# A block's second low half moved behind the last addition, with a split wait, a new ScalarE order and fewer filler matmuls

## The chip, the core and the metric

The kernel runs on one core of one Trainium2 chip. The metric is the time in microseconds of one execution on the device. A core has engines that each work through their own instructions in order and wait for one another by semaphores: TensorE (matrix multiplications, PE in the profile), VectorE (DVE), ScalarE (ACT), GpSimd (POOL), and SyncE (SP), which issues the transfers.

## The reference, cut to what matters

The input has 16 images of 256 channels and 56x56 pixels. Two layers follow each other.

```python
def _gn(v, G=32, eps=1e-5): ...          # group normalisation: 32 groups of 8 channels

# layer 0: an involution. Per pixel, 9 weights for each of 16 groups of channels
t = relu(batchnorm(einsum('bchw,oc->bohw', _gn(x), w1)))         # 256 -> 64
weight = einsum('bchw,oc->bohw', t, w2) + b2                     # 64 -> 9 * 16
x = x + (weight * patches(_gn(x))).sum(over the 9 taps)
# layer 1: a 3x3 convolution 256 -> 256 with binary weights: scale * sign(weights)
x = x + conv3x3(_gn(x), scale * sign(weights))
```

## The kernel before, in words

The channels lie on 128 partitions in two halves (`t` = 0, 1). An image is worked in 7 blocks of 8 rows (`NB`), numbered `b`, or `g` over all images. Each engine's program is a `step(im)` for an image `im.n` with a loop over `j` = 0 to 6, and all engines run the same steps. Images 0, 1, 14 and 15 are written out; 2 to 13 run in a loop with two images in its body.

**Layer 0 of block g.** PE computes the hidden units (`hidden`, L974), ACT turns them into `T` (L512, L516) and DVE their low part (`low_activations`, L766). PE makes three weight tiles (`weight_tile`, L985), each of which ACT copies (`high`, WH, L523) and DVE completes (`low_rows`, WZ, L773). PE spreads each row of three taps over the partitions (`broadcast`, L1000). DVE multiplies: row 0 (`products`, L738), row 1 (L740, L742), row 2 (L745), the ninth tap (`last_product`, L753), and adds the last term (`final_term`, L759). POOL adds the products up (L436). The next block's row 0 of `broadcast` overwrites the bank from which `final_term` reads, and so waits for it (`last_ready`).

**Layer 1 of image n-1** runs in the same steps. When the statistics are there, each block b is split into a high f16 part and a rest: ACT writes the normalised values of half t into a bank of PSUM (`split`, L534) and, with t = 0, the high part of both halves (L540); DVE subtracts (`low_half`, HL, L781) and counts up `low_ready`. The bank is the same for both halves, so ACT's next `split` waits for the `low_half` before it. PE convolves block b two steps later (`convolve`, L1019): 72 matmuls, in order of output half `o` and then of input half t: the first 18 read t = 0, the next 18 t = 1, and so again for the second output half. DVE adds the result (`residual`, L788). The convolution reads one row beyond the block, so block b needs the halves of block b + 1.

**Where the halves are made.** Step 1 makes block 0 and the first half of block 1, and at its very end the second half of block 1; steps 2 to 6 make block j, its second half ahead of `last_product`.

**Image 0** (`early_step`) has no convolution beside it. PE helps with the additions (`add_products`, L1044), ACT moves their sum (`early_sum`, L555), and short matmuls whose result nobody reads (`keep_clock`, L1051) stand at three places of each step. ACT prepares the signs of the convolution's weights (`signs`, L548, L550).

**Statistics.** ACT sums each image's input in 8 pieces (`x_piece`, two instructions each, L465) a step or more ahead of their use, and the 7 blocks after layer 0 (`x1_piece`, L465). DVE, PE, DVE, ACT (`root`, L560) and DVE make scale and bias of them (L680 to L708). In image 1 this chain for image 0 stands in the open, since no convolution runs beside it yet.

## Time and profile before

| | us |
|---|---|
| median of 3 runs | 2061.02 (2060.6 to 2063.66) |
| the profiled execution | 2066.16 |
| its span, first to last instruction | 2064.4 |
| TensorE busy, of the span | 1985.4 (96%) |
| VectorE busy | 1811.7 (88%) |
| GpSimd busy | 1673.3 (81%) |
| ScalarE busy | 1241.9 (60%) |

The mean granted clock of TensorE was 0.987 of full speed. Image 0 takes the span from about 25 to 130 us, image 1 from 130 to about 288 us with the first convolutions from 167 us, each further image some 122 us, and the last convolution ends the span. A share of 96% says that TensorE's program is nearly the whole time; what an edit can win is in the remaining idle time and in TensorE's own work. In the lists of instructions below, a bracket at the end of a row is the engine's idle time before it and the instruction that ended it, and "x8" counts instructions: a matmul of f32 counts as two.

### The profile page before, as it was taken

Reading aid. Unit: us, or ns where it says so; the run is one execution under the profiler, and the core shown is the slowest. Engines: PE = TensorE matmul, PEld = TensorE weight load, DVE = VectorE, ACT = ScalarE, POOL = GpSimd, SP = SyncE. Lnnn points to the kernel's source line nnn. Section 1 sums busy time; section 2 is a strip of 40 time slices with the busy share of each in tenths; the row PEclk is TensorE's granted clock in tenths of the full one; section 3 lists DMA queues with packets and bytes.
Section 4 is the critical chain, followed back from the end, with each engine's and each line's share of the span. In section 5 each row is a group of like instructions: output and inputs, shape, how many; then the busy total and the mean of one; then the engine's idle time right before and its main releaser. Section 6 shows DMA issues by size and latency. Waiting matters only on the chain.

```text
span 2064.4 us, 33210 instructions
## 1 busy us (share of the span) xinstructions
PE 1985.4 (96%) x10910; PEld 978.0 (47%) x10910; DVE 1811.7 (88%) x2101; ACT 1241.9 (60%) x2120; POOL 1673.3 (81%) x795
## 2 busy tenths in 40 slices
PE   7968999999999999999999999999999999999999
PEld 4533444444444444444444444444444444444455
DVE  6888989888898989989898999988899998899866
ACT  6767565665756657565665757566565665755431
POOL 3688888888888888888888888888888888888861
PEclk9988999999999999999999999999999999999999
DMA  4100202002020110202002020200202011000001
GB/s 179 63 1 10 90 28 90 28 28 92 28 90 27 56 63 28 90 21 88 29 27 90 28 91 28 90 28 28 92 28 90 27 42 75 26 27 30 28 36 54
DMA packets 36162, 108.08 MB, mean 52 GB/s; under 512 B 2960, under 2 KB 30704, under 8 KB 31984
## 3 DMA queue, kind: packets, MB, share of 16 engines
q1 hardware_dynamic: 35952, 105.55, 13.3%
q8 instruction: 99, 1.62, 0.3%
q14 instruction: 111, 0.91, 0.1%
HBM read 54.16 MB, written 51.38 MB: 51 GB/s over the span
## 4 chain that ended last, share of the span: by engine, by line
PE 71%; ACT 7%; DVE 7%; issue 6%; POOL 1%; ACTq 0%; DVEq 0%; POOLq 0%
PE PS L1019 56%; ACT JUNK_X L465 5%; PE PS L985 5%; PE PS L1000 4%; PE PS L974 3%; PE PS L1160 3%; DVE HL L781 1%; ACT PS L534 1%; DVE PROD L740 1%; DVE WZ L773 1%; DVE PROD L759 1%; DVE PS L753 1%; ACT HL L540 1%; DVE PROD L742 0%; ACT WH L523 0%
## 5 line engine op out<-in xcount | busy, mean ns | idle before, releaser
L1019 PE MATMUL PS<-HL,CW 128*128 128x456 f16 (+1 forms) x7560 | 1552.6, 355 | 15.2 <-DVE HL L781 15.2
L436 POOL TENSOR_TENSOR X<-X,PROD 128x912 f32<-128x912 f32 x630 | 1337.9, 2124 | 92.5 <-POOL X L436 49.3
L1019 PEld LDWEIGHTS PS<-HL,CW 128*128 128x128 f16 x7560 | 710.6, 97 | 739.3 <-issue 98.3
L523 ACT ACTIVATE WH<-PS,B,MASK 96x456 f16<-96x456 f32 x336 | 243.8, 726 | 335.2 <-PE PS L985 334.0
L465 ACT ACTIVATE JUNK_X<-X 128x784 f16<-128x784 f32 (+1 forms) x464 | 411.0, 888 | 15.2 <-POOL X L436 10.5
L738 DVE TENSOR_TENSOR PROD<-PS,XN 128x2736 f32<-128x2736 f32 x112 | 336.6, 3006 | 54.5 <-PE PS L1000 47.4
L436 POOL TENSOR_TENSOR X<-PROD 128x912 f32<-128x912 f32 x105 | 223.5, 2128 | 179.9 <-DVE PROD L738 179.9
L745 DVE TENSOR_TENSOR PROD<-PS,XN 128x1824 f32<-128x1824 f32 x112 | 230.3, 2056 | 68.1 <-PE PS L1000 54.5
L512 ACT ACTIVATE T<-PS,BNF 64x228 f16<-64x228 f32 x224 | 120.3, 537 | 269.9 <-PE PS L974 266.8
L773 DVE SCALAR_TENSOR_TENSOR WZ<-PS,B,WH 96x456 f16<-96x456 f32 x336 | 228.5, 680 | 26.2 <-ACT WH L523 25.9
L740 DVE TENSOR_TENSOR PROD<-PS,XN 128x1824 f32<-128x1824 f32 x112 | 229.5, 2049 | 7.5 <-PE PS L1000 4.6
L985 PE MATMUL PS<-T,W 128*96 128x456 f16 x672 | 189.8, 364 | 8.1 <-DVE WZ L773 5.0
L534 ACT ACTIVATE PS<-X,NORM_UP 128x448 f32<-128x448 f32 x210 | 150.8, 718 | 71.1 <-DVE HL L781 53.3
L1000 PE MATMUL PS<-WZ,SEL 32*128 32x456 f16 x1008 | 125.1, 364 | 37.0 <-DVE PROD L759 20.8
L781 DVE TENSOR_TENSOR HL<-PS,HL 128x448 f16<-128x448 f32 x210 | 129.9, 618 | 26.5 <-ACT PS L534 26.5
L788 DVE SCALAR_TENSOR_TENSOR X<-PS,CSC,X 128x448 f32<-128x448 f32 x210 | 142.4, 678 | 10.2 <-PE PS L1019 6.5
L742 DVE SCALAR_TENSOR_TENSOR PROD<-PS,BACK,XN 128x912 f32<-128x912 f32 x112 | 129.5, 1156 | 0.0
L502 ACT ACTIVATE XN<-X,NORM_UP 128x896 f32<-128x896 f32 x112 | 125.8, 1124 | 1.5 <-DVE NORM_UP L708 1.5
L759 DVE SCALAR_TENSOR_TENSOR PROD<-PS,BACK,PROD 128x912 f32<-128x912 f32 x105 | 122.6, 1168 | 3.7
L540 ACT ACTIVATE HL<-X,NORM_UP 128x896 f16<-128x896 f32 x105 | 118.2, 1126 | 0.0
L974 PE MATMUL PS<-XN,W 128*64 128x228 f32 x896 | 113.4, 374 | 4.4 <-DVE GRP L688 3.3
L753 DVE TENSOR_TENSOR PS<-PS,XN 128x912 f32<-128x912 f32 x105 | 116.3, 1107 | 0.5
(81 smaller groups left out, 980.3 us busy)
## 6 DMA issues: line engine op xcount, KB each, us to landing
out_dram<-X SPq DMA_DIRECT2D x111, 448.0 KB, 2.9
X<-x_dram SPq DMA_DIRECT2D x30, 1568.0 KB, 9.8
X<-x_dram SPq DMA_DIRECT2D x4, 784.0 KB, 6.9
X<-conv_w_dram SPq DMA_DIRECT2D x1, 2304.0 KB, 11.9
out_dram<-X SPq DMA_DIRECT2D x2, 224.0 KB, 1.9
X<-w2t_dram SPq DMA_DIRECT2D x1, 144.0 KB, 7.1
SEL<-sel_dram SPq DMA_DIRECT2D x1, 72.0 KB, 6.5
GAVG<-group_avg_dram SPq DMA_DIRECT2D x1, 64.0 KB, 8.1
```

What stands on the lines that cost most here:

```text
L436: pool.tensor_tensor(acc, PROD[:, 0, :, :] if i == 1 else acc, PROD[:, k, :, :], ALU.add).then_inc(added, 2 if i == 1 else 1)
L465: act.activation(junk, src, func, accum_out=PART[:, kind, h, piece:piece + 1]).then_inc(sums_ready[kind], 1)
L523: act.activation(WH[:, buf, :], PS[0:TPT * WROWS, WTILE, 0:WIDE], ACT.Identity, bias=B2[:, 2, i:i + 1], scale=MASK[:, :]).then_inc(high_re ...
L534: act.activation(pixels_of_one(PS[:, UP, 0:WIDE]), pixels_of_one(X1[:, parity, t, wide_of(b)]), ACT.Identity, bias=bias, scale=scale).then ...
L738: dve.tensor_tensor(PROD[:, 0:3, :, :], weights(0, 3), shifted(j, 0, 3), ALU.mult).then_inc(prod_done, 3)
L740: dve.tensor_tensor(PROD[:, 3:6:2, :, :], weights(3, 2, 2), shifted(j, 3, 2, 2), ALU.mult).then_inc(prod_done, 2)
L745: dve.tensor_tensor(PROD[:, 6:8, :, :], weights(6, 2), shifted(j, 6, 2), ALU.mult).then_inc(prod_done, 2)
L773: dve.scalar_tensor_tensor(out=WZ[:, buf, i, :], in0=PS[0:TPT * WROWS, WTILE, 0:WIDE], scalar=B2[:, 1, i:i + 1], in1=WH[:, (buf + i) % 2, ...
L974: ins = pe.matmul(PS[units(half), HID, 0:PART_WIDE], W1[:, t, :], XN[:, t, inner(b)][:, columns(half)], start=t == 0, stop=t == KT - 1)
L985: ins = pe.matmul(PS[0:TPT * WROWS, WTILE, 0:WIDE], W2[:, h, TPT * WROWS * i:TPT * WROWS * (i + 1)], T[:, buf, :], start=h == 0, stop=h == 1)
L1000: ins = pe.matmul(PS[:, BCAST + r, 0:WIDE], SEL[rows, r, :], WZ[rows, buf, row, :], start=True, stop=True)
L1019: ins = pe.matmul(PS[:, CONV + o, rows], CW[:, t, k, P * o:P * (o + 1)], HL[:, h, t, tap_of(b, k)][:, rows], start=first, stop=last)
```

## The change

It has four parts.

1. **VectorE.** In steps 1 to 6 the half that stood ahead of `last_product` stands behind `final_term` (the first half of block 1 in step 1, the second half of block j after it). The second half of block 1 moves from the end of step 1 to step 2, behind row 0 of the products.
2. **TensorE's wait.** A convolution waited at its first matmul for both halves of the next block. Now it waits there for the half t = 0, and at its 19th matmul for the half t = 1.
3. **ScalarE.** In image 0 the input pieces stand around the first `high` of the next block, and `signs` behind the second, ahead of `early_sum`. In image 1 the pieces move to the end of steps 0 to 3, two in each; before, they stood ahead of the second `high`, as 3, 1, 2 and 2.
4. **TensorE in image 0.** The four filler matmuls at the end of steps 0 to 5 go; those at the two other places stay.

```diff
@@ ScalarE, early_step
                 normalise(*norm_block(im, j))
-                if j < SIGN_PARTS:
-                    signs(j)
+                if j < 4:
+                    x_piece(im.n + 1, 1 - im.parity, 2 * j)
                 high(g, 0, buf)
+                if j < 4:
+                    x_piece(im.n + 1, 1 - im.parity, 2 * j + 1)
                 if j >= 1:
                     x1_piece(im.n, im.parity, j - 1)
                 if j == 4:
                     root(0, im.n + 1)
                 high(g, 1, (buf + 1) % 2)
+                if j < SIGN_PARTS:
+                    signs(j)
                 early_sum(j, im.parity, j)
-                if j < 4:
-                    for piece in (2 * j, 2 * j + 1):
-                        x_piece(im.n + 1, 1 - im.parity, piece)
@@ ScalarE, step
-                    if j < 5 and im.after:
+                    if j < 5 and im.after and not second:
                         for piece in ((0,1,2),(3,),(4,5),(6,7),())[j]:
                             x_piece(im.n + 1, 1 - im.parity, piece)
...
                     if j == 0 and im.before:
                         root(1, im.n - 1)
+                    if j < 4 and second:
+                        for piece in (2 * j, 2 * j + 1):
+                            x_piece(im.n + 1, 1 - im.parity, piece)
@@ VectorE, step
                         products(g, parity, j, 0)
+                    if j == 2 and im.before:
+                        low_half(n - 1, 1, 1)
...
                         products(g, parity, j, 2)
-                    if j >= 1 and im.before:
-                        low_half(n - 1, j, 0 if j == 1 else 1)
                     if im.here:
                         last_product(g, j)
                         if not early(g):
                             final_term(g, parity, PROD[:, SUMS - 1, :, :], LAST_TAP)
+                    if j >= 1 and im.before:
+                        low_half(n - 1, j, 0 if j == 1 else 1)
...
                         low_rows(next_g, 1, buf)
-                    if j == 1 and im.before:
-                        low_half(n - 1, 1, 1)
@@ TensorE, convolve
-                    if first and o == 0:
-                        pe.wait_ge(low_ready, (n * NB + min(b + 1, NB - 1) + 1) * KT)
+                    if o == 0 and (k, h) == tile_order[0][1:]:
+                        pe.wait_ge(low_ready, (n * NB + min(b + 1, NB - 1)) * KT + t + 1)
@@ TensorE, early_step
                 add_products(g, 3, 4)
-                if j < NB - 1:
-                    keep_clock(4)
-                else:
+                if j == NB - 1:
                     sum_weights()
```

VectorE's row from row 2 of the products in step 1 to the low activations in step 2, before (HL is a low half, WZ `low_rows`, T `low_activations`):

```order
L745 TENSOR_TENSOR PROD<-PS,XN 128x1824
L781 TENSOR_TENSOR HL<-PS,HL 128x8x56
L753 TENSOR_TENSOR PS<-PS,XN 128x2x456
L759 SCALAR_TENSOR_TENSOR PROD<-PS,BACK,PROD 128x912
L773 SCALAR_TENSOR_TENSOR WZ<-PS,B,WH 96x456
L781 TENSOR_TENSOR HL<-PS,HL 128x8x56
L738 TENSOR_TENSOR PROD<-PS,XN 128x2736
L766 SCALAR_TENSOR_TENSOR T<-T,PS 64x228 x2
```

The same stretch of VectorE in the changed kernel (its lines are four higher):

```order
L749 TENSOR_TENSOR PROD<-PS,XN 128x1824
L757 TENSOR_TENSOR PS<-PS,XN 128x2x456
L763 SCALAR_TENSOR_TENSOR PROD<-PS,BACK,PROD 128x912
L785 TENSOR_TENSOR HL<-PS,HL 128x8x56
L777 SCALAR_TENSOR_TENSOR WZ<-PS,B,WH 96x456
L742 TENSOR_TENSOR PROD<-PS,XN 128x2736
L785 TENSOR_TENSOR HL<-PS,HL 128x8x56
L770 SCALAR_TENSOR_TENSOR T<-T,PS 64x228 x2
```

The final term is one instruction nearer to the front, and the second half of block 1 now stands behind row 0 of the next block's products. The count of instructions is the same.

ScalarE's row in image 1, from the first `high` of step 0 to the hidden units of step 1, before (128x896 is a piece of layer 0's result, 128x784 one of the next input):

```order
L523 ACTIVATE WH<-PS,B,MASK 96x456
L465 ACTIVATE JUNK_X,PART<-X 128x896 x2
L465 ACTIVATE JUNK_X,PART<-X 128x784 x6
L523 ACTIVATE WH<-PS,B,MASK 96x456
L560 ACTIVATE SD<-VAR 128x1
L512 ACTIVATE T<-PS,BNF 64x228 x2
```

The same stretch of ScalarE in the changed kernel:

```order
L523 ACTIVATE WH<-PS,B,MASK 96x456
L465 ACTIVATE JUNK_X,PART<-X 128x896 x2
L523 ACTIVATE WH<-PS,B,MASK 96x456
L560 ACTIVATE SD<-VAR 128x1
L465 ACTIVATE JUNK_X,PART<-X 128x784 x4
L512 ACTIVATE T<-PS,BNF 64x228 x2
```

The input pieces, two in place of three, stand behind the second `high` and the root.

## Rows read from the trace of the kernel before

**Rows 1.** The page, part 1: busy time, share, instructions of TensorE.

```profile
PE 1985.4 (96%) x10910; PEld 978.0 (47%) x10910; DVE 1811.7 (88%) x2101; ACT 1241.9 (60%) x2120; POOL 1673.3 (81%) x795
```

**Rows 2.** TensorE's waits, whole span: for whom, total us, times, longest.

```profile
PE PS L1000 <- DVE PROD L759: 20.8, 29, 5.8
PE PS L1019 <- DVE HL L781: 15.2, 14, 1.2
```

**Rows 3.** TensorE in image 0, in time: start us, us, instruction, count, idle.

```profile
56.14 0.37 PE L1000 MATMUL PS<-WZ,SEL 32*128 32x456 f16 x3
59.88 0.37 PE L1000 MATMUL PS<-WZ,SEL 32*128 32x456 f16 x3 [1.04 <-DVE PROD L738]
...
69.99 1.05 PE L1051 MATMUL PS<-GAVG 128*128 128x128 f32 x8
70.98 0.37 PE L1000 MATMUL PS<-WZ,SEL 32*128 32x456 f16 x3
...
115.81 0.37 PE L1000 MATMUL PS<-WZ,SEL 32*128 32x456 f16 x3
...
129.47 0.50 PE L1029 MATMUL PS<-ONES,X 128*128 128x1 f32 x4
129.91 0.37 PE L1000 MATMUL PS<-WZ,SEL 32*128 32x456 f16 x3
```

**Rows 4.** VectorE in image 0: the ninth tap of the block before 56.14 us.

```profile
53.63 1.10 DVE L753 TENSOR_TENSOR X<-PS,XN 128x912 f32<-128x912 f32 x1
```

**Rows 5.** By stretches: length, busy us (count) of each engine, granted clock, DMA.

```profile
36.00:60.00 24.00, 21.80 (x116) 13.19 (x114) 18.46 (x14) 17.58 (x33) 11.96 (x6) 1.00 0.00 1
410.00:415.00 5.00, 3.37 (x18) 1.54 (x19) 3.79 (x4) 3.66 (x8) 2.98 (x2) 0.78 0.01 3
```

**Rows 6.** ScalarE at the turn from step 0 to 1 of image 1.

```profile
141.42 0.84 ACT L465 ACTIVATE JUNK_X<-X 128x784 f16<-128x784 f32 x1
...
146.46 0.71 ACT L523 ACTIVATE WH<-PS,B,MASK 96x456 f16<-96x456 f32 x1
...
149.85 1.10 ACT L512 ACTIVATE T<-PS,BNF 64x228 f16<-64x228 f32 x2 [0.96 <-PE PS L974]
```

**Rows 7.** VectorE at the same turn.

```profile
147.21 0.69 DVE L773 SCALAR_TENSOR_TENSOR WZ<-PS,B,WH 96x456 f16<-96x456 f32 x1 [3.70 <-ACT WH L523]
...
152.84 0.79 DVE L766 SCALAR_TENSOR_TENSOR T<-T,PS 64x228 f16<-64x228 f16 x2
```

**Rows 8.** TensorE in image 1: the first convolution of the kernel.

```profile
167.37 2.25 PE L1019 MATMUL PS<-HL,CW 128*128 128x456 f16 x6 [0.26 <-DVE HL L781]
```

**Rows 9.** TensorE in step 2 of image 4, an image with the clock kept.

```profile
535.15 0.37 PE L1000 MATMUL PS<-WZ,SEL 32*128 32x456 f16 x3 [0.66 <-DVE PROD L759]
...
537.60 1.24 PE L1019 MATMUL PS<-HL,CW 128*128 128x456 f16 x6 [1.15 <-DVE HL L781]
...
543.14 0.55 PE L985 MATMUL PS<-T,W 128*96 128x456 f16 x2
...
553.40 0.37 PE L1000 MATMUL PS<-WZ,SEL 32*128 32x456 f16 x3 [0.33 <-DVE PROD L759]
```

**Rows 10.** ScalarE there: the second `high` of step 1.

```profile
535.48 0.71 ACT L523 ACTIVATE WH<-PS,B,MASK 96x456 f16<-96x456 f32 x1
```

**Rows 11.** VectorE there, from step 1 into step 2.

```profile
532.16 0.63 DVE L781 TENSOR_TENSOR HL<-PS,HL 128x448 f16<-128x448 f32 x1
...
533.84 1.17 DVE L759 SCALAR_TENSOR_TENSOR PROD<-PS,BACK,PROD 128x912 f32<-128x912 f32 x1
536.22 0.69 DVE L773 SCALAR_TENSOR_TENSOR WZ<-PS,B,WH 96x456 f16<-96x456 f32 x1 [1.21 <-ACT WH L523]
...
541.83 0.68 DVE L773 SCALAR_TENSOR_TENSOR WZ<-PS,B,WH 96x456 f16<-96x456 f32 x1
```

**Rows 12.** TensorE in step 2 of image 3, an image in which the clock fell.

```profile
412.93 2.27 PE L1019 MATMUL PS<-HL,CW 128*128 128x456 f16 x6 [1.15 <-DVE HL L781]
...
430.61 0.37 PE L1000 MATMUL PS<-WZ,SEL 32*128 32x456 f16 x3 [0.61 <-DVE PROD L759]
```

## The prediction

> **What bounds the kernel now.** I read the page's first part, then TensorE's waits over the whole span, then the engines' instructions in time at three places: image 0, the first steps of image 1, and the turn from step 1 to step 2 of the later images. TensorE is busy for 96% of the span [rows 1]: its own program is the time, and every wait or instruction taken from it on this path comes off the end. The waits [rows 2] name two things that the change touches: the broadcast of a new block waits for the final term (20.8 us in 29 times) and a convolution waits for a low half (15.2 us in 14 times, that is once in each of the images 1 to 14).
>
> The two waits stand together. In image 4 the broadcast of step 2 waits 0.66 us, the convolution after it 1.15 us, and one step later the broadcast 0.33 us [rows 9]. The 13 images 2 to 14 repeat this; in nine of them step 2 takes some 18.3 us. In the other four (images 3, 7, 11 and 14) the first six convolution matmuls take 2 to 2.3 us in place of 1.24 [rows 9, 12]: the engine has gone to its lower level, 1.2 GHz for 2.4, right behind the two idle times, and the stretch shows a granted clock of 0.78 [rows 5]. From that convolution to the next step's broadcast it is 430.61 - 412.93 = 17.68 us against 553.40 - 537.60 = 15.80, so a fall costs 1.9 us.
>
> **The change part by part: the images 2 to 14.** VectorE is ordered as before but for the low half, which starts 0.54 us ahead of its successor (532.16 to the ninth tap at 532.70). Without it in front, the final term starts at 533.30 and ends at 534.47 [rows 11], and the broadcast's wait shrinks from 0.66 to 0.12. The first half of block 1 follows at 534.4 and is done at 535.0; TensorE comes to the convolution at about 535.9 (broadcast and hidden units take 1.3 us) and no longer waits for the second half. So TensorE is 0.54 + 1.15 = 1.69 us ahead.
>
> It doesn't keep that. What comes next on VectorE hangs on ScalarE's second `high` at 535.48 [rows 10]: `low_rows` can't start before 536.22, row 0 of the products follows 0.62 us later, at 536.84, and the second half of block 1, which stood between the two, now stands behind it. So everything from the low activations on stays where it was, and `low_rows` of the third tile still runs from 541.83 to 542.51 [rows 11]. TensorE waits for this one at the weight tile that ran at 543.14 [rows 9] and now can't run before 542.6. I also expect about 0.2 us at the broadcast of row 1 (row 0 of the products ends at 539.84) and 0.3 us at the 19th matmul (the second half ends near 540.5); both lie inside what the weight tile waits anyway. The lead is cut to 543.14 - 542.6 = 0.54 us. At the next broadcast the 0.33 (or 0.61) us go too, as the final term of step 2 now ends about 0.55 us earlier and TensorE gets there later relative to it. An ordinary image gains 0.54 + 0.33 = 0.87 us; bounds are 0.33 and 0.66 + 1.15 + 0.33 = 2.14. I take 0.9, nine times: 8 us.
>
> In the four images with a fall the two idle times that precede it, 0.66 and 1.15 us within 3 us, give way to 0.1, 0.2, 0.3 and 0.6 us spread over 8. A single idle time of 1.04 us in every block of image 0 [rows 3] left the granted clock at 1.00 [rows 5]. So I expect no fall: 1.9 + 0.9 = 2.8 us each, four times: 11 us (bounds 3.6 and 16). Image 15, which has no input pieces, gains the 0.5 us of the earlier final term, an estimate. Steps 3 to 6 have no TensorE wait to win. Sum for the images 2 to 15: 20 us.
>
> **Image 0.** TensorE sets the step: its work and one wait of 1.04 us for row 0 of the products make 70.98 - 56.14 = 14.84 us [rows 3]. Four fillers at the end take 70.98 - 69.99 = 0.99 us. The next broadcast also waits for VectorE's ninth tap, which ends 54.73 - 56.14 = 1.4 us ahead of it [rows 3, 4]; so 0.99 us can be taken with 0.4 to spare. The last step shows the same: it has no such fillers but the weights' sum (0.44 us) and took 129.91 - 115.81 = 14.10 us. That is 14.10 - 0.44 = 13.66 without either, where 14.84 - 0.99 leaves 13.85; the other 0.19 is found in the steps in which the input pieces stood ahead of the hidden units, and the new order of ScalarE should return it, four times. ScalarE is busy for 17.58 of 24 us there [rows 5], which is 10.9 us of a step of 14.84, and fits into 13.7. Sum: 6 x 0.99 + 4 x 0.19 = 6.7 us (bounds: 0, if VectorE or ScalarE becomes late by what TensorE saves, and 7; below nothing is the slower rival).
>
> **Image 1.** Here VectorE and ScalarE set the time, not TensorE. Six instructions of input pieces hold ScalarE from 141.42 to 146.46 [rows 6], and VectorE waits 3.70 us for the `high` behind them [rows 7]. Gone, `low_rows` runs at 143.5, and the chain of the statistics 3.7 us earlier. Then the root comes 1.5 to 1.8 us behind it, at about 145.3 and four piece instructions behind it (4 x 0.84 = 3.4 us), the hidden units are taken up at 148.8 and done 1.6 later [rows 6], and the low activations start at about 150.4 instead of 152.84 [rows 7]: 2.4 us are left. At the end of step 1 the final term is 0.54 earlier, as above, and the first convolution, which starts at 167.37 [rows 8], loses its 0.26 too: 3.2 us (bounds 0 and 4.5; less if the pieces at the end of steps 1 to 3 make ScalarE late for the hidden units).
>
> **Sum.** 20 + 6.7 + 3.2 = 30 us. The profiled execution took 2066.2, so its like would take 2036. The median of the runs is 2061.0, 5.1 lower; 2061.0 - 30 = 2031. Part of the 5 us may be falls of the clock that the runs had fewer of, and what they didn't have can't be saved. I predict between the two: 2033 us.
>
> **A rule against it.** The Trainium skill, TensorE: Matmul & The Clock Gate, section "A second HAM failure mode: psum-queue depth-cycling", tells of a kernel in which frequent micro-idles between groups of matmuls made the clock swing, each swing with its price. By that rule four small waits in place of two larger ones would be no cure, and the sum would be that of the first rival. The trace agrees that short idles can bring it down (4 images of 13), but not that number alone does.
>
> **The rivals.**
> - *The falls stay.* Four images still fall, from the waits that remain at the row 1 broadcast, the 19th matmul and the weight tile. For it: falls come in only 4 of 13 images with equal waits, so their cause is not fully in the waits. Against it: 1.04 us alone did nothing in image 0. 4 x 1.9 = 7.6 us less: 2041.
> - *ScalarE's new order gives nothing.* Pieces and `signs` ahead of `early_sum` delay POOL and with it VectorE's ninth tap, which waits for POOL; image 0 keeps its 14.8 us, and image 1 its chain. 6.7 + 3.2 us less: 2043. Against it: 10.9 us of work in 13.7.
> - *Slower: image 0 loses the clock.* Without the fillers TensorE goes to 1.2 GHz in image 0 and stays there. Convolution matmuls took 2.27 / 1.24 = 1.83 times as long there [rows 9, 12], so the 12.6 us of work in a step (13.7 less the wait of 1.04) become 23 and the step is 9.4 us longer than the 13.7. All six steps: 56 us, 2089. It decides from 30 / 9.4, a little over three slow steps. Against it: the fillers that go stand between busy matmuls with no idle time behind them, and the last step without them kept its speed.
> - *No new wait at all.* VectorE is no limit, and ordinary images gain 2.1 us: 13 x 1.2 = 16 us more, 2017.
>
> **How the numbers follow.** Forecast 0.60, the falls stay 0.17, ScalarE's order 0.12, clock lost 0.05, no new wait 0.03, and 0.03 for no change of any size. The range 2026 to 2044 takes in the first three, and the 5 us between profile and median. A difference under 0.2% (4 us) can't be told from none. Faster 0.91, same 0.03, slower 0.06.
>
> **What the profile after would show.** The waits for HL and for the final term fall from 15 and 21 us to a few; a new wait of TensorE's weight tile for `low_rows` of some 0.6 us in step 2 of each image; six convolution matmuls always near 1.24 us from image 2 on; steps of image 0 of 13.7 us at clock 1.00; the first convolution 10 us earlier, near 157.5. Wrong would be steps of image 0 above 14.5, a clock under 1.00 there, or a convolution in step 2 at half speed.

## The result, and the profile after

The changed kernel takes 2035.84 us (median of 4 runs, 2033.95 to 2037.14) against 2062.34 us (2060.6 to 2065.49) for the kernel before on the same chip: a ratio of 0.9873, with a 95% interval of 0.9859 to 0.9886. That is 26.5 us faster. The profiled executions differ by more: 2066.16 before, 2033.95 after, 32.2 us apart, and their spans 2064.4 and 2032.1. The predicted time was 2033 us in a range of 2026 to 2044. Over the two occasions on which the kernel before ran 19 times each its median was 2064.15 and 2064.5 us; against those the gain is some 28.5 us.

The page after, part 1:

```profile
PE 1974.3 (97%) x10862; PEld 966.0 (48%) x10862; DVE 1814.4 (89%) x2101; ACT 1241.7 (61%) x2120; POOL 1672.7 (82%) x795
```

TensorE's waits after, over the whole span (for whom: total us, times, longest):

```profile
PE PS L989 <- DVE WZ L777: 13.4, 16, 3.1
PE PS L1004 <- DVE PROD L742: 10.1, 9, 1.9
PE PS L1004 <- DVE PROD L763: 7.4, 13, 5.4
...
PE PS L1023 <- DVE HL L785: 2.0, 12, 0.2
```

Against [rows 2] (the lines of the changed kernel are four higher): the wait for the final term went from 20.8 us in 29 times to 7.4 in 13, and 5.4 of the 7.4 are one wait in image 1. The wait for a low half went from 15.2 us to 2.0. What grew is the weight tile's wait for `low_rows` (WZ), from 5.0 us in 3 times to 13.4 in 16. TensorE has 48 instructions fewer, the fillers of 6 steps as pairs [rows 1].

TensorE in step 2 of image 4 after, in time (start us, us, instruction, count, idle before and who ended it):

```profile
520.05 0.37 PE L1004 MATMUL PS<-WZ,SEL 32*128 32x456 f16 x3 [0.17 <-DVE PROD L763]
520.35 0.99 PE L978 MATMUL PS<-XN,W 128*64 128x228 f32 x8
521.28 1.24 PE L1023 MATMUL PS<-HL,CW 128*128 128x456 f16 x6
...
525.27 0.37 PE L1004 MATMUL PS<-WZ,SEL 32*128 32x456 f16 x3
525.80 1.58 PE L1023 MATMUL PS<-HL,CW 128*128 128x456 f16 x8 [0.16 <-DVE HL L785]
527.94 0.59 PE L989 MATMUL PS<-T,W 128*96 128x456 f16 x2 [0.56 <-DVE WZ L777]
...
537.84 0.37 PE L1004 MATMUL PS<-WZ,SEL 32*128 32x456 f16 x3
```

The reader is to lay this beside [rows 9]. The waits of 0.66, 1.15 and 0.33 us are gone; 0.17, 0.16 and 0.56 have come. Step 2 takes 537.84 - 520.05 = 17.79 us where it took 18.25.

Where the new waits come from is on VectorE, in the same stretch:

```profile
518.74 1.17 DVE L763 SCALAR_TENSOR_TENSOR PROD<-PS,BACK,PROD 128x912 f32<-128x912 f32 x1
519.82 0.62 DVE L785 TENSOR_TENSOR HL<-PS,HL 128x448 f16<-128x448 f32 x1
521.61 0.69 DVE L777 SCALAR_TENSOR_TENSOR WZ<-PS,B,WH 96x456 f16<-96x456 f32 x1 [1.17 <-ACT WH L523]
522.22 2.99 DVE L742 TENSOR_TENSOR PROD<-PS,XN 128x2736 f32<-128x2736 f32 x1
525.13 0.61 DVE L785 TENSOR_TENSOR HL<-PS,HL 128x448 f16<-128x448 f32 x1
```

VectorE has its final term and the first half of block 1 done early and then stands idle for 1.17 us, until ScalarE's second `high` (520.86 to 521.57) is there. The 0.61 us of the second half were not saved: it now stands behind row 0 of the products and delays what follows there.

Image 0, TensorE's second broadcast (row 1 of the taps) in four of the steps:

```profile
57.44 0.37 PE L1004 MATMUL PS<-WZ,SEL 32*128 32x456 f16 x3 [1.04 <-DVE PROD L742]
...
71.19 0.37 PE L1004 MATMUL PS<-WZ,SEL 32*128 32x456 f16 x3 [1.04 <-DVE PROD L742]
84.95 0.37 PE L1004 MATMUL PS<-WZ,SEL 32*128 32x456 f16 x3 [1.04 <-DVE PROD L742]
99.77 0.37 PE L1004 MATMUL PS<-WZ,SEL 32*128 32x456 f16 x3 [1.88 <-DVE PROD L742]
```

A step is now 71.19 - 57.44 = 13.75 us where it was 14.84 [rows 3]. Step 5 (the steps count from 0) has a wait of 1.88 us, where the kernel before had 1.47, and from 84.95 to 99.77 it is 14.8 us. The first broadcast of image 1 comes at 123.88, 6.0 us earlier than before [rows 3], 0.3 of it from the start of the span; the first convolution of the kernel starts at 158.01 with no wait, 9.4 us earlier than in [rows 8].

The first six convolution matmuls of step 2 take 1.24 us in every image from image 2 on. The images 3, 7, 11 and 14, in which the clock fell before [rows 12], are like the others; here image 3:

```profile
399.63 1.24 PE L1023 MATMUL PS<-HL,CW 128*128 128x456 f16 x6
```

### The profile page after: what moved, and what is told of

Read it like the earlier page. It is cut to its first block, busy times and chain, and to the rows that moved or that the text cites. A ratio compares the mean times of both kernels' runs of the same rounds, so it can differ in the third digit from the quotient of the medians.

```text
span 2032.1 us, 33186 instructions
## 1 busy us (share of the span) xinstructions
PE 1974.3 (97%) x10862; PEld 966.0 (48%) x10862; DVE 1814.4 (89%) x2101; ACT 1241.7 (61%) x2120; POOL 1672.7 (82%) x795
## 3 DMA queue, kind: packets, MB, share of 16 engines
q1 hardware_dynamic: 35952, 105.55, 13.5%
## 4 chain that ended last, share of the span: by engine, by line
PE 79%; DVE 9%; issue 7%; ACT 3%; POOL 0%; DMA 0%; SPq 0%; DVEq 0%; ACTq 0%; POOLq 0%
PE PS L1023 60%; PE PS L989 5%; PE PS L1004 4%; PE PS L978 4%; PE PS L1162 3%; PE PS L1048 3%; ACT JUNK_X L465 2%; DVE WZ L777 1%; DVE PROD L742 1%; DVE PROD L744 1%; DVE HL L785 1%; DVE T L770 1%; ACT PS L534 1%; DVE PROD L746 1%; DVE X L792 1%
## 5 line engine op out<-in xcount | busy, mean ns | idle before, releaser
L777 DVE SCALAR_TENSOR_TENSOR WZ<-PS,B,WH 96x456 f16<-96x456 f32 x336 | 228.2, 679 | 21.7 <-ACT WH L523 21.3
L989 PE MATMUL PS<-T,W 128*96 128x456 f16 x672 | 189.1, 363 | 16.1 <-DVE WZ L777 13.4
L989 PEld LDWEIGHTS PS<-T,W 128*96 128x96 f16 x672 | 76.6, 123 | 81.6 <-DVE WZ L777 22.6
## 6 DMA issues: line engine op xcount, KB each, us to landing
X<-conv_w_dram SPq DMA_DIRECT2D x1, 2304.0 KB, 11.9
```

What stands on the lines that cost most here:

```text
L777: dve.scalar_tensor_tensor(out=WZ[:, buf, i, :], in0=PS[0:TPT * WROWS, WTILE, 0:WIDE], scalar=B2[:, 1, i:i + 1], in1=WH[:, (buf + i) % 2, ...
L989: ins = pe.matmul(PS[0:TPT * WROWS, WTILE, 0:WIDE], W2[:, h, TPT * WROWS * i:TPT * WROWS * (i + 1)], T[:, buf, :], start=h == 0, stop=h == 1)
```

## Experiments

The names in brackets are those by which the expectations speak of the kernels. Unless a text says otherwise, each kernel is the kernel before with the edit shown. Where several kernels ran with one kernel before, its time is the median of that occasion.

### One: only the fillers (e1_fillers)

```diff
@@ TensorE, early_step
-                if j < NB - 1:
-                    keep_clock(4)
-                else:
+                if j == NB - 1:
                     sum_weights()
```

> The kernel before without the four filler matmuls at the end of steps 0 to 5 of image 0, nothing else. Theory (TensorE sets these steps and the fillers are on its path): each step loses 0.99 us, 14.84 to 13.85, all at a granted clock of 1.00; the first broadcast of image 1 comes 5.5 to 6 us earlier, and the time falls by 6 us, a ratio near 0.997. Rival (VectorE or ScalarE becomes late by as much): steps stay above 14.5, no change. Rival (the clock falls without them): some steps take over 20 us at a clock under 1.00, and the time grows.

Measured: 2062.47 us against 2064.15, ratio 0.9995 (0.9985 to 1.0006). No gain that could be told from none. TensorE in one step of image 0:

```profile
55.24 0.37 PE L1000 MATMUL PS<-WZ,SEL 32*128 32x456 f16 x3
...
62.96 0.56 PE L985 MATMUL PS<-T,W 128*96 128x456 f16 x2 [0.35 <-DVE WZ L773]
...
66.00 0.37 PE L1000 MATMUL PS<-WZ,SEL 32*128 32x456 f16 x3 [0.28 <-DVE PROD L742]
66.51 0.59 PE L985 MATMUL PS<-T,W 128*96 128x456 f16 x2
...
70.09 0.37 PE L1000 MATMUL PS<-WZ,SEL 32*128 32x456 f16 x3
```

ScalarE in the same step:

```profile
55.35 1.02 ACT L555 ACTIVATE X<-PS,BACK 128x912 f32<-128x912 f32 x1 [2.33 <-PE PS L1044]
56.27 0.85 ACT L465 ACTIVATE JUNK_X<-X 128x784 f16<-128x784 f32 x1
...
59.63 1.09 ACT L512 ACTIVATE T<-PS,BNF 64x228 f16<-64x228 f32 x2
```

And VectorE:

```profile
61.30 0.80 DVE L766 SCALAR_TENSOR_TENSOR T<-T,PS 64x228 f16<-64x228 f16 x2 [2.46 <-ACT PS L516]
```

The four fillers are gone from this step and it still takes 70.09 - 55.24 = 14.85 us. A second loop holds it, and it goes through ScalarE: `early_sum` (L555) at 55.35, four instructions of input pieces behind it, only then the hidden units at 59.63, VectorE's low activations, for which it waited 2.46 us, at 61.30, by way of `low_rows` TensorE's weight tile at 66.51, the last additions, and the next `early_sum` at 70.19. In the kernel before, with its fillers, `early_sum` starts at 55.35 and 70.19 too, and the weight tile between them is this one:

```profile
66.51 0.59 PE L985 MATMUL PS<-T,W 128*96 128x456 f16 x2
```

So the second loop was 14.84 us long there as well, and the fillers, which stand behind the last additions, lay beside it.

The image as a whole has two more differences. Step 0 takes 14.73 us where it took 15.82. In step 5 the wait for row 0 of the products grows from 1.47 to 2.06 us and the clock falls behind it (eight matmuls of f32 take 5.02 us for 3.33), so the step takes 16.47 us where it took 15.07. Without this fall the fillers alone would have been worth about 1 us, an estimate from the times of these two steps and the 1.7 us of the fall.

### Two and three: only ScalarE's order in image 0, and both together (e6_early, e7_both)

```diff
@@ ScalarE, early_step
-                if j < SIGN_PARTS:
-                    signs(j)
+                if j < 4:
+                    x_piece(im.n + 1, 1 - im.parity, 2 * j)
                 high(g, 0, buf)
+                if j < 4:
+                    x_piece(im.n + 1, 1 - im.parity, 2 * j + 1)
...
                 high(g, 1, (buf + 1) % 2)
+                if j < SIGN_PARTS:
+                    signs(j)
                 early_sum(j, im.parity, j)
-                if j < 4:
-                    for piece in (2 * j, 2 * j + 1):
-                        x_piece(im.n + 1, 1 - im.parity, piece)
```

> The kernel before with ScalarE's new order in image 0 alone; all fillers stay. After the run with the fillers alone removed (steps of image 0 still 14.84 us) the theory is that two loops set these steps together: TensorE's work with its fillers, and early_sum, four input pieces, hidden units, low activations and back to early_sum. Taking one away leaves the other. Expected: steps 0 to 4 at 14.7 to 14.75 us, in all 0.5 us or less, no measurable change. Rival (ScalarE's order was the whole bound): steps at 13.8, 6 us less.

Measured: 2064.19 against 2064.5, ratio 0.9997 (0.9987 to 1.0007). In the trace a step is 70.20 - 55.56 = 14.64 us, so the 0.19 us of the prediction are there. Image 0 is 1.1 us shorter in all, where 0.5 or less were expected, and this is too small to be told from none. With ScalarE's loop out of the way and the fillers in place, 14.64 us is also the length of TensorE's own loop: in the kernel before it was the shorter of the two.

The same order together with the first experiment's edit:

> The kernel before with ScalarE's new order in image 0 and without the four fillers at the end of its steps; images 1 to 15 as before. Theory of two loops: only together do they give way. Steps of 13.75 us, first broadcast of image 1 near 123.9, 5.5 to 6 us less than before (ratio near 0.997). Rival (the two add up as predicted, 6 x 0.99 from the fillers and 0.76 from the order): the same sum here, but then the fillers alone should have brought 5.9.

Measured: 2058.78 us against 2064.5, ratio 0.9972 (0.996 to 0.9984), 5.7 us. TensorE in image 0 and at the start of image 1:

```profile
54.14 0.37 PE L1001 MATMUL PS<-WZ,SEL 32*128 32x456 f16 x3
...
67.89 0.37 PE L1001 MATMUL PS<-WZ,SEL 32*128 32x456 f16 x3
...
124.32 0.37 PE L1001 MATMUL PS<-WZ,SEL 32*128 32x456 f16 x3
```

The step is 13.75 us, and image 1 begins 129.91 - 124.32 = 5.6 us earlier. What follows: neither the fillers nor ScalarE's order bring anything alone that the medians could show (about 1 us each by the traces), the two together 5.7 us. Neither edit has a price of its own.

### Four: only the split wait (e2_split)

```diff
@@ TensorE, convolve
-                    if first and o == 0:
-                        pe.wait_ge(low_ready, (n * NB + min(b + 1, NB - 1) + 1) * KT)
+                    if o == 0 and (k, h) == tile_order[0][1:]:
+                        pe.wait_ge(low_ready, (n * NB + min(b + 1, NB - 1)) * KT + t + 1)
```

> The kernel before with TensorE's wait split alone; VectorE makes the halves where it did. Theory (VectorE's chain behind the second high sets step 2): the 1.15 us wait of the convolution goes in all images, but about 0.6 us come back at the weight tile that waits for low_rows of the third tile, and the broadcast of step 2 still waits 0.66. An ordinary image gains some 0.55 us. Whether the falls of the clock in 4 of 13 images go is what the run tells: if it takes both idle times together, there are none and the time falls by about 7 + 7.6 = 15 us; if one of 0.66 is enough, they stay and it is about 7 us. Rival (no new wait): 1.15 us in each ordinary image, 15 us without a fall's share.

Measured: 2052.27 us, ratio 0.9944 (0.9928 to 0.9961), 11.9 us. TensorE in step 2 of image 4:

```profile
530.95 0.37 PE L1000 MATMUL PS<-WZ,SEL 32*128 32x456 f16 x3 [0.66 <-DVE PROD L759]
...
538.36 0.59 PE L985 MATMUL PS<-T,W 128*96 128x456 f16 x2 [0.26 <-DVE WZ L773]
...
548.67 0.37 PE L1000 MATMUL PS<-WZ,SEL 32*128 32x456 f16 x3 [0.33 <-DVE PROD L759]
```

The 0.66 us at the broadcast stand as before, the 1.15 us at the convolution are gone, and the clock falls in none of the images 2 to 14. So 0.66 us in this place, without the 1.15, did not lower the clock in any of 13 images. Step 2 takes 17.72 us here, for 18.25 before: the 0.5 us that were expected. By the spans the gain is 2064.4 - 2050.3 = 14.1 us, near the 15 of the expectation; the medians show 11.9.

### Five: the split wait and VectorE's order (e3_images)

The fourth's edit and the three moves of `low_half` in the diff above, with ScalarE and image 0 as before.

> The kernel before with the split wait and VectorE's new order, but ScalarE and the fillers as before. Theory: the images 2 to 15 as in the changed kernel, image 0 as before, image 1 only the 0.5 to 0.8 us of the earlier final term. First broadcast of image 1 near 129.9, six convolution matmuls of step 2 at 1.24 us in all images from 2 on, a weight tile's wait of 0.56. Time 18 to 21 us down if the falls were the runs' own share too, 12 to 15 if the runs before had fewer falls than the profiled one. Against the split alone VectorE's order brings 4 to 7 us more.

Measured: 2043.12 us, ratio 0.9895 (0.9878 to 0.9911), 21.0 us. TensorE's waits in step 2 of image 4:

```profile
529.50 0.37 PE L1000 MATMUL PS<-WZ,SEL 32*128 32x456 f16 x3 [0.17 <-DVE PROD L759]
...
535.25 1.58 PE L1019 MATMUL PS<-HL,CW 128*128 128x456 f16 x8 [0.16 <-DVE HL L781]
...
537.38 0.59 PE L985 MATMUL PS<-T,W 128*96 128x456 f16 x2 [0.56 <-DVE WZ L773]
```

These are the three waits of the changed kernel, and there is no fall. VectorE's order is worth 21.0 - 11.9 = 9.1 us on top of the split wait, more than the 4 to 7 that were expected.

### Six: only ScalarE's order in image 1 (e4_second)

```diff
@@ ScalarE, step
-                    if j < 5 and im.after:
+                    if j < 5 and im.after and not second:
...
+                    if j < 4 and second:
+                        for piece in (2 * j, 2 * j + 1):
+                            x_piece(im.n + 1, 1 - im.parity, piece)
```

> The kernel before with ScalarE's new order in image 1 alone (two input pieces at the end of each of steps 0 to 3). Theory: low_rows at the turn of step 0 waits under 1 us in place of 3.7, the low activations of step 1 come 2.4 us earlier and not 3.7, since four pieces now stand ahead of the hidden units; the first convolution starts 2.4 to 3 us earlier, and the time falls by as much (ratio 0.9985 to 0.999, hardly clear of what can be measured; the trace tells). Rival (the pieces only move the wait): the first convolution within 0.5 us of 167.4.

Measured: 2061.41 us, ratio 0.9984 (0.9975 to 0.9994), 2.7 us.

```profile
151.79 0.96 PE L988 MATMUL PS<-T,W 128*96 128x456 f16 x2 [3.08 <-DVE WZ L776]
...
162.10 0.56 PE L1003 MATMUL PS<-WZ,SEL 32*128 32x456 f16 x3 [5.77 <-DVE PROD L762]
```

The broadcast before the first convolution runs at 162.10, where the kernel before had it at 164.82: 2.7 us. The first convolution follows without a wait at 164.32, 3.1 us earlier than in [rows 8]; 0.1 of it is from before image 1.

The parts add up: 21.0 (five) + 5.7 (three) + 2.7 (six) = 29.4 us, against 26.5 measured for the whole (by its interval 23.5 to 29.1) and 29.8 when it was measured again (experiment twelve). The sum of the parts can't be told from the whole.

### Seven: the changed kernel with the old single wait (e5_onewait)

```diff
@@ TensorE, convolve
-                    if o == 0 and (k, h) == tile_order[0][1:]:
-                        pe.wait_ge(low_ready, (n * NB + min(b + 1, NB - 1)) * KT + t + 1)
+                    if first and o == 0:
+                        pe.wait_ge(low_ready, (n * NB + min(b + 1, NB - 1) + 1) * KT)
```

> The changed kernel with TensorE's old single wait for both halves. Theory (the split is what lets the second half of block 1 be made late): the first convolution of step 2 waits until that half is done behind row 0 of the products, some 4.5 us in each of the images 2 to 14; an image grows by 3 to 4 us, and with falls of the clock behind the long idle time by up to 6: 2085 to 2110. Rival (the order alone brings the gain): near 2036.

Measured: 2108.25 us, ratio 1.0216. In image 4:

```profile
538.84 2.27 PE L1023 MATMUL PS<-HL,CW 128*128 128x456 f16 x6 [4.53 <-DVE HL L785]
```

With the second half of block 1 behind row 0 of the products, a convolution that waits for both halves stands still for 4.53 us and then runs at the lower level (2.27 us for six matmuls). Step 2 takes 22.85 us. Compared with the changed kernel that is 72.4 us for 14 such steps, 5.2 each. VectorE's new order is only good with the split wait.

### Eight: an input piece out of step 1 (v2_pieces)

The changed kernel, where the new wait of 0.56 us hangs on ScalarE's second `high`. In the images 2 to 14 the fourth piece moves from step 1 to step 0:

```diff
@@ ScalarE, step
-                        for piece in ((0,1,2),(3,),(4,5),(6,7),())[j]:
+                        for piece in ((0,1,2,3),(),(4,5),(6,7),())[j]:
```

> The changed kernel, with the fourth input piece of images 2 to 13 made in step 0 in place of step 1 (0,1,2,3 / none / 4,5 / 6,7). Theory: what is left of the waits in step 2 hangs on ScalarE's second high of step 1, which that piece delays by 1.7 us. Without it low_rows, row 0 of the products, the second half of block 1 and low_rows of the third tile come 0.6 to 1.2 us earlier; TensorE's waits of 0.17, 0.17 and 0.56 us in step 2 go, 0.9 us in each of 13 images: 10 to 12 us less, near 2025. Rival (VectorE is full there and sets the time itself): under 3 us.

Measured: 2019.64 us (2018.86 to 2020.98), ratio to the kernel before 0.9786 (0.9768 to 0.9804); 16.2 us below the changed kernel, and the fastest kernel of this study. TensorE in step 2 of image 4:

```profile
519.12 0.37 PE L1004 MATMUL PS<-WZ,SEL 32*128 32x456 f16 x3 [0.16 <-DVE PROD L763]
...
524.47 1.58 PE L1023 MATMUL PS<-HL,CW 128*128 128x456 f16 x8
525.89 0.55 PE L989 MATMUL PS<-T,W 128*96 128x456 f16 x2
...
535.75 0.37 PE L1004 MATMUL PS<-WZ,SEL 32*128 32x456 f16 x3
```

The waits at the convolution and at the weight tile are gone, and step 2 takes 16.63 us for 17.79. Thirteen images with 1.16 us make 15.1 us; the two profiled spans differ by 2032.1 - 2018.6 = 13.5, as this one began its image 0 0.6 us later and took 0.9 us longer in step 2 of image 1, where the clock came back later. The gain was expected at 10 to 12. The term that was short is the image's: 0.9 us expected, 1.16 won, of which 0.56 and 0.16 are the two waits and the rest is short idle time between instructions; the 0.16 us at the broadcast stayed.

### Nine and ten: fewer fillers in image 0 (v3_keep4, e8_nofill)

The eighth kernel, first without the three fillers ahead of the third broadcast:

```diff
@@ TensorE, early_step
-                keep_clock(3)
                 broadcast(g, buf, 2)
```

> The version with the moved fourth piece, and in image 0 also without the three fillers ahead of the third broadcast; only the four behind the weight tile stay. They take 0.76 us of TensorE in each of 7 steps. Theory (TensorE's work is now the longest loop of image 0): steps of 13.0 us, 5 us less than with them. Rival (the loop over early_sum, POOL's additions, the statistics' pieces and the second high, which had about 0.4 us to spare, takes over): steps of 13.3 to 13.5, 2 to 3 us less. The granted clock should stay 1.00, as the idle times do not grow.

Measured: 2041.97 us (2034.29 to 2043.66), ratio 0.9879 (0.9854 to 0.9903): 22 us slower than the eighth, where some us faster were expected. Image 0 doesn't explain it; image 1 starts within 0.3 us of where it did. In its first steps image 0 is shorter (13.1 us each), but step 5 has a wait of 2.77 us and the clock falls behind it. TensorE's waits have one new row, of a line that no edit of this study touched:

```profile
PE PS L978 <- issue: 11.4, 5, 2.5
```

The first of these five in time, at the start of image 4:

```profile
484.95 0.37 PE L1004 MATMUL PS<-WZ,SEL 32*128 32x456 f16 x3 [0.51 <-issue]
485.25 0.61 PE L978 MATMUL PS<-XN,W 128*64 128x228 f32 x4
488.30 0.61 PE L978 MATMUL PS<-XN,W 128*64 128x228 f32 x4 [2.44 <-issue]
488.84 1.84 PE L1023 MATMUL PS<-HL,CW 128*128 128x456 f16 x6
```

In the middle of the eight matmuls of the hidden units, which wait for nothing between the fourth and the fifth, TensorE stands still for 2.44 us ("issue": nothing that the trace shows released it), and behind it the clock falls. It happens five times, at 488.30, 732.48, 976.41, 1220.82 and 1466.35, each time just behind the jump back of the loop over pairs of images. The five steps take 21.69, 20.78, 21.42, 22.90 and 21.35 us, where the same step without such a wait takes 17.36: 21.3 us more, 11.4 of waits and the rest, 2.0 us each, at the lower clock.

Then without the other four fillers too:

```diff
@@ TensorE, early_step
-                keep_clock(4)
                 broadcast(g, buf, 1)
```

> As the one before, and without the four fillers behind the weight tile too: no filler is left in the steps of image 0. They stand ahead of a wait for row 0 of the products, so that wait grows from 1.04 to 2.0 us in each step, and nothing else is shorter. Theory (fillers there serve the clock alone, and a single wait of 2 us can bring it down): some steps show L1048's first eight matmuls at 5 us in place of 3.3 and a granted clock under 1.00; each such fall costs 1.5 to 2 us; with falls in two to five steps 3 to 8 us more than with the fillers. Rival (a single idle of 2 us is harmless, as 1.88 was in one step of the changed kernel): the same time within 1 us.

Measured: 2022.32 us, ratio 0.9794 (0.9778 to 0.9811), 2.7 us above the eighth kernel, a difference within the two intervals; image 1 starts 3.4 us later (127.81 for 124.39). The five waits in the loop are gone again, and the images 2 to 14 have no fall. The price is in image 0, here in step 5:

```profile
101.82 0.37 PE L1004 MATMUL PS<-WZ,SEL 32*128 32x456 f16 x3 [3.66 <-DVE PROD L742]
102.12 5.03 PE L1048 MATMUL PS<-PROD,X 128*128 128x456 f32 x8
```

Eight matmuls that take 3.33 us at the higher level take 5.03 behind this wait.

### Eleven: the removed fillers, put back in another place (v4_moved)

The ninth kernel had 21 fillers fewer than the eighth ahead of the loop, and the tenth 49. So the code of the loop stood at another place in the program in each. The ninth kernel with 21 fillers in image 1:

```diff
@@ TensorE, step
+                    if j == 1 and isinstance(n, int) and n == 1:
+                        keep_clock(21)
                     if im.here:
                         broadcast(g, buf, 0)
```

> v3_keep4 with its removed number of fillers put back elsewhere: 21 fillers (42 records) stand in image 1 ahead of the first broadcast of step 1, where TensorE was idle for 5.37 us, so that everything behind them, the loop over pairs of images too, stands again as many instructions from the program's start as in v2_pieces. Images 0, 1 and 2 to 13 compute what v3_keep4 does. In v3_keep4 TensorE stood still once in each turn of the loop (five times 1.90 to 2.47 us, between the fourth and the fifth matmul of `hidden` behind the first broadcast, released by nothing that the trace shows), and the clock fell behind it. Theory A (the place of the loop's instructions in the program decides: the next piece of the instruction stream comes too late behind the loop's jump): these five waits are gone, only the 0.2 to 0.7 us ahead of the broadcast stay, no fall behind them, and the time is v2_pieces' 2019.6 within 4 us (2016 to 2023): image 0 as in v3_keep4 (which reached image 1 0.3 us later than v2_pieces), fillers of 5.5 us at the higher clock or 8 us at the lower against 5.4 us of idle time, and from 0 to 2 us back because the matmuls behind them find the higher clock. Theory B (the shorter image 0 itself, its 2.77 us wait and its fall of the clock, or some state that it leaves, brings the waits): image 0 is as in v3_keep4, the five waits and falls stay, 2038 to 2044. If neither, the waits sit in another place of the loop, 2025 to 2045.

Measured: 2024.25 us (2024.06 to 2025.55), ratio 0.9813 (0.9795 to 0.983). From TensorE's waits:

```profile
PE PS L1004 <- issue: 0.5, 2, 0.3
```

That is all that is left of waits named issue. TensorE in image 1, where the fillers stand:

```profile
139.06 6.46 PE L1055 MATMUL PS<-GAVG 128*128 128x128 f32 x42
145.45 0.37 PE L1004 MATMUL PS<-WZ,SEL 32*128 32x456 f16 x3
```

The five waits at L978 are gone with their falls, and what was taken out of image 0 is still out. So the place of the loop in the program decided, not image 0 itself: theory A. The time lies 1.3 us above the band that I gave, because the fillers did not come to stand ahead of the 5.37 us wait, but one step earlier, where TensorE had only 0.92 us to spare, and held image 1 up by 161.78 - 156.60 = 5.2 us.

The Trainium skill, Advanced Engine Details and Errata, section "ISA Cache", gives TensorE 128 KB for its instructions, in lines of 16 KB that hold 256 instructions each. The five waits would fit code that has to be loaded again behind a jump, but this is an argument: no run here shows that a line was missing, or which.

### Twelve: the changed kernel once more (after_again)

> The changed kernel once more, for its ratio on the chip of these runs and for a second trace. Theory (the spread of the kernel before, 2058.6 to 2067.8 over its runs, is the number of falls of the clock in step 2; the changed kernel has none there): its runs lie within 3 us of each other, the trace shows six convolution matmuls at 1.24 us in step 2 of every image from 2 on, and the ratio is 0.986 to 0.988, about 28 us against a kernel before at 2064. Rival (falls are in it too, other runs would show them): a trace with steps 2 at 2 us for six.

Measured: 2035.66 us (2034.12 to 2036.41) against 2065.49, ratio 0.9855 (0.9839 to 0.9872), 29.8 us, with no fall in step 2 of any image from image 2 on. Its runs lie within 2.3 us, those of the kernel before over the whole study between 2058.6 and 2067.8. But image 0 differs from the first trace:

```profile
99.99 0.37 PE L1004 MATMUL PS<-WZ,SEL 32*128 32x456 f16 x3 [1.88 <-DVE PROD L742]
100.29 5.00 PE L1048 MATMUL PS<-PROD,X 128*128 128x456 f32 x8
```

Behind the same wait of 1.88 us the eight matmuls take 5.00 us for 3.33: here the clock fell, the granted clock is 0.88 from 98 to 112 us, and step 5 takes 16.27 us where it took 14.59. So the changed kernel can lose the clock in one step of image 0, which costs 1.7 us.

## Why the prediction was right, and where it was not

**Ordinary images.** 0.54 + 0.33 = 0.87 us were worked out and 0.9 taken. From image 4 to image 5 the distance went from 122.11 to 121.04 us: 1.07. The path was as told: 0.17 us left at the broadcast (0.12 expected), 0.16 at the 19th matmul (0.3), 0.56 at the weight tile (0.6). Of what the term lacked, 0.12 us lie in step 3 (17.31 before, 17.19 after), in which the prediction saw nothing to win. And the odd images won more: their step 2 took 18.53 us before, since the next broadcast waited 0.61 us in place of 0.33, and takes the same 17.79 after. So the term was 1.07 us in an even and 1.35 in an odd image, where 0.9 was taken; over 13 images that is about 4 us too little.

**Falls of the clock.** The step said that four falls go, at 1.9 us each beyond the ordinary gain. They went in the changed kernel, and experiments four and five had none either. Their size was taken too large: 17.68 us of image 3, with a wait of 0.61 at its end, were laid beside 15.80 of image 4, with 0.33. Against images of its own kind a step 2 with a fall is 20.12 - 18.53 = 1.6 us longer, so the four were worth some 6.5 us and not 7.6. That this and the ordinary term were off in opposite directions is luck.

Which idle time brought the falls is shown in part. Experiment four took the 1.15 us away and left the 0.66: no falls. That 1.15 us alone would not have done it was not tested in this place; for it speaks that the single waits in image 0 of the kernel before, of 1.04 us and of 1.47 (at 104.90), had no fall behind them. The first rival, falls that stay, did not happen. Small waits close together, of which the Trainium skill's "TensorE: Matmul & The Clock Gate", section "A second HAM failure mode: psum-queue depth-cycling", warns, are there in every image, and the granted clock was 1.00 from 515 to 545 us.

**The sum for images 2 to 15.** Up to the start of step 2 of image 2 (image 2 itself begins at 253.53 us in the kernel before, and not near 288, where image 1 was said to end) the changed kernel is 288.37 - 277.36 = 11.0 us ahead, in the whole span 32.3: 21.3 us for the rest, and 0.5 of the 11.0 are image 2's too. That is 21.8 where 20 were expected.

**Image 0: the sum nearly held, its working failed.** "6 x 0.99 + 4 x 0.19" gave each edit a price: 5.9 us for the fillers, 0.8 for ScalarE's order. By itself the first brought nothing that could be measured (experiment one, steps of 14.85 us). The steps that failed are "TensorE sets the step" and "The next broadcast also waits for VectorE's ninth tap, which ends 54.73 - 56.14 = 1.4 us ahead of it [rows 3, 4]; so 0.99 us can be taken with 0.4 to spare": they looked at one of two loops. The other, from `early_sum` over four instructions of input pieces to the hidden units, the low activations and TensorE's weight tile, was 14.84 us long, and TensorE's own 14.64. The reading that ScalarE is busy for 10.9 us of 14.84 missed it, since a loop with idle time in it can still be the longest one. The new order shortens this loop, the fillers' end the other. Together they gave 13.75 us a step (13.7 expected). From the first broadcast of image 0 to that of image 1 it was 104.4 us and is 98.7: 5.8 us for the 6.7 of the sum, and half of what is missing is in step 5, whose wait grew from 1.47 to 1.88 us. The second trace of the changed kernel shows one of the signs by which the prediction would be wrong, a clock under 1.00 in image 0, in this step alone and for 1.7 us; the rival of a clock lost in all six steps did not happen.

**Image 1.** 3.2 us expected, 3.3 measured up to the first convolution (9.36 less the 6.03 by which the image began earlier), 2.9 of it from ScalarE's order alone (experiment six). VectorE's wait for `high` of 3.70 us [rows 7] is gone, and the low activations come 2.6 us earlier relative to the start of the image (2.4 expected). From the first convolution it is 16.09 us to the first broadcast of the next step where it was 17.21: 0.8 us because the clock comes back sooner, the rest mostly a wait of 0.25 us for the final term that is gone. The prediction had nothing for this, and the part of the clock is chance: in the eighth kernel, whose image 1 has the same program, step 2 of it took 19.24 us for 18.31.

**The total.** 30 us were worked out for the profiled execution; it gained 32.3 by the spans: 0.3 at the start, 5.8 in image 0 (6.7 expected), 3.3 + 1.1 in image 1 (3.2), 21.8 in the images 2 to 15 (20). The medians gained 26.5, and 29.8 when measured again. The forecast stood between 2036 and 2031 and came 2.8 us below the median. That the runs of before had fewer falls than the profiled one, with four, was a guess. Four other kernels keep both waits of the kernel before in step 2, and their traces show three falls (experiment one, in the images 5, 9 and 13), three (six), four (two) and three (three), not in the same images. So the number of falls does change from run to run; with 1.6 us for one it explains 1.6 us of the 5 between profile and median, and the rest is open. The changed kernel's runs lie within 3.2 us, and within 2.3 in experiment twelve, the many more of the kernel before within 9.1.

## What to carry to other kernels

Where filler or spare work is to be taken from the bounding engine, look for the second loop of about the same length before giving it a price: follow each hand-over round once, by start times, and don't go by busy shares. A convolution or other long consumer should wait for the half that it reads next; that also frees the producer to put the other half behind more urgent work. And when an edit in straight code slows a loop that it doesn't touch, read the waits named "issue" ahead of any other explanation, and move the loop by the same number of instructions to test it.

## What the runs showed of the hardware

- The lower level of the clock follows idle time, but no single length decides, and the same wait can end either way. 0.66 and 1.15 us within 3 us: a fall in 4 of 13 images, and in 3, 3, 4 and 3 of 13 in the four other kernels that have both. 0.66 alone, and 0.17, 0.16 and 0.56 spread over 8 us: none. 1.04 us alone: never in image 0. 1.88 us in image 0: no fall in four traces (the changed kernel, experiments three, seven and eight), a fall in the second trace of the changed kernel. In image 0 of the tenth kernel four waits of 1.93 us: a fall behind two of them (the eight matmuls at 58.99 and 117.11 took 4.69 and 4.65 us for 3.33), and none behind 2.34 us at 86.64. 2.06 (first kernel), 2.77 (ninth), 3.66 (tenth) and 4.53 us (seventh, in all 13 images): a fall. A fall in step 2 costs 1.6 us against an image of the same kind, one in step 5 of image 0 1.7.
- The position of a loop in TensorE's program moved the time by some 20 us: five stand-stills of 1.90 to 2.47 us behind the jump back, each with a fall behind it, came with 21 fillers fewer ahead of the loop and went both with 28 more taken out and with the 21 put back. Waits of 0.2 to 0.7 us at the same jump, in some of its five turns or in all, are in every kernel, the one before too.
